# Layer 1 of a two-layer image kernel: five-column sums on VectorE, and the reciprocal on ScalarE

## The edit

VectorE norms each tile into rows padded by two zeros at both ends (GpSimd clears these buffers ahead of layer 1) and sums five columns by three additions over the whole tile: pairs, fours, fives. ScalarE squares x and the sums. TensorE takes the 20-channel sums of both squares; for the denominator these come first, ScalarE copies them out, and one multiplication by the banded matrix (scaled by the counts) sums five columns. ScalarE forms exp(-ln(den)), VectorE improves it by a Newton step with the sign turned, multiplies by the numerator, and subtracts this from x1, read out of PSUM where TensorE has transposed it. GpSimd has no work in the slots of layer 1. The first tile is cut in two units (2 and 6 rows). In the scan, ScalarE's tables are loaded by an instruction of their own, where before a probe activation of one element brought the load about.

The diff, cut to its core (`band_w`, the old matrix for columns, and the semaphores' declarations are left out; UNITS lists the units as tile, first row, end row):

```diff
@@ buffers and banks
+        padded_at = KC * ROWS * PADDED
+        x_pad = [by_rows(conv_out_flat[:, n * padded_at:(n + 1) * padded_at], PADDED) for n in range(2)]
+        x_pairs = by_rows(conv_out_flat[:, 2 * padded_at:3 * padded_at], PADDED)
+        win = [by_rows(conv_in_flat[:, n * KC * TT:(n + 1) * KC * TT], W) for n in range(2)]
+        sq = [by_rows(v, W) for v in (w_out[:].rearrange("p k c -> p (k c)")[:, 0:KC * TT], x_dt[:].rearrange("p u c -> p (u c)"))]
+        recip, newton, ratio = pair_at(conv_in_flat, 2 * KC * TT), pair_at(gate_flat, SUBS * C), pair_at(gate_flat, (SUBS + 2) * C)
+        box_c_sq = pair_at(conv_out_flat, 3 * padded_at)
+        l1_num = [turned[:, 0], turned[:, 1], ring[0]]
+        l1_den = [ring[1], y_sums[:, 1], y_sums[:, 0]]
@@ GpSimd
             ln_root(NSUB - 1)
+            e.wait_ge(y_summed, START + NSUB)
+            e.memset(conv_out_flat[:, 0:3 * padded_at], 0.0).then_inc(l1_padded, 1)
             root(1)
-            def l1_add(q, t, i):
-                total = num_den[q % L1_BUFFERS][:, 0]
-                e.wait_ge(l1_reciprocal, q + 1)
-                e.tensor_tensor(total, total, rec[:, i % 2], ALU.mult).then_inc(l1_terms, 1)
-                e.wait_ge(out_stored[i], START + t * 16)
-                e.wait_ge(l1_terms, q + 1)
-                e.tensor_tensor(out_b[:, i], total, x1_t[q % L1_BUFFERS], ALU.add).then_inc(l1_out, 1)
-            def l1_slot(t, u, i, stages=3, last=False):
-                if stages > 2:
-                    l1_add(t * SUBS + i - 2, t if i >= 2 else t - 1, (i - 2) % SUBS)
-            walk_layer1(l1_slot)
-            end = TILES
-            for i in (SUBS - 2, SUBS - 1):
-                l1_add((end - 1) * SUBS + i, end - 1, i)
@@ TensorE
-            def l1_stage1(q, u, i):
-                e.wait_ge(l1_squared, START + q * 2)
+            def den(q):
+                e.wait_ge(l1_sq_copied, q + 1)
+                e.matmul(l1_den[q % 3][:, 0:C], band_wn, box_c_sq[q % 2], start=True, stop=True).then_inc(l1_den_boxed, 1)
+            def box_c(out, v):
                 for k in range(KC):
-                    mm = e.transpose(proj[0][:, k * P:(k + 1) * P], xg[u][:, k, i * P:(i + 1) * P], ident[:])
-                mm.then_inc(l1_transposed, 1)
-            def l1_stage2(q, i):
-                e.wait_ge(l1_squared, START + q * 2 + 2)
-                e.wait_ge(l1_box_w_read, START + q * 2)
-                for src, band, n in ((xg_t, band_w, 0), (sq_t, band_wn, 1)):
-                    for k in range(KC):
-                        mm = e.matmul(turned[:, n, k * P:(k + 1) * P], src[:, i % 2, k * P:(k + 1) * P], band,
-                                      start=True, stop=True)
-                mm.then_inc(l1_box_w, 1)
-            def l1_stage3(q, i):
-                e.wait_ge(l1_box_w_read, START + q * 2 + 2)
-                e.wait_ge(l1_sums_copied, START + q - 1)
-                for src, n in ((qw, 1), (s2, 0)):
-                    for k in range(KC):
-                        mm = e.matmul(l1_sums(i)[:, n, BAND_LO[k]:BAND_HI[k]], src[:, i % 2, k * P:(k + 1) * P],
-                                      band_c[:, k, 0:BAND_HI[k] - BAND_LO[k]], start=(k == 0), stop=(k == KC - 1),
-                                      skip_group_check=True)
-                e.wait_ge(l1_sums_copied, START + q)
+                    mm = e.matmul(out[:, BAND_LO[k]:BAND_HI[k]], v(k), band_c[:, k, 0:BAND_HI[k] - BAND_LO[k]],
+                                  start=(k == 0), stop=(k == KC - 1), skip_group_check=True)
+                return mm
+            for q in range(NSUB):
+                t, i = q // SUBS, q % SUBS
+                two = slice(i * (BC_ROWS - 2), (i + 1) * (BC_ROWS - 2))
+                unit = t + 1 if t or i else 0
+                def of(v, k):
+                    return v[t % 2][:, k, two].rearrange("p r w -> p (r w)")
+                e.wait_ge(l1_squared, 2 * unit + 2)
+                if q > 2:
+                    e.wait_ge(l1_ratio, q - 2)
+                box_c(l1_den[q % 3], lambda k: of(sq, k)).then_inc(l1_sq_boxed, 1)
+                if q:
+                    den(q - 1)
+                box_c(l1_num[q % 3], lambda k: of(win, k))
+                if q > 1:
+                    e.wait_ge(l1_out, START + q - 1)
                 for k in range(KC):
-                    mm = e.transpose(proj[1][:, k * P:(k + 1) * P], xb[:, k, q * P:(q + 1) * P], ident[:])
+                    mm = e.transpose(proj[q % 2][:, k * P:(k + 1) * P], xb[:, k, q * P:(q + 1) * P], ident[:])
                 mm.then_inc(l1_box_c, 1)
-            def l1_slot(t, u, i, stages=3, last=False):
-                q = t * SUBS + i
-                if i == 0:
-                    e.wait_ge(l1_x_ready, START + t + 1)
-                l1_stage1(q, u, i)
-                if stages > 1:
-                    l1_stage2(q - 1, (i - 1) % SUBS)
-                if stages > 2:
-                    l1_stage3(q - 2, (i - 2) % SUBS)
-            walk_layer1(l1_slot)
-            q = end * SUBS
-            l1_stage2(q - 1, SUBS - 1)
-            l1_stage3(q - 2, SUBS - 2)
-            l1_stage3(q - 1, SUBS - 1)
+            den(NSUB - 1)
@@ ScalarE, in each slot of the scan, twice
-                act(table_probe[:, 0:1], minus_half[:, 0:1], ACT.Exp)
+                e.preload_act_table_set(EXP_TABLES)
@@ ScalarE
-            e.wait_ge(gn_rstd, 2)
+            e.preload_act_table_set(LN_TABLES)
             e.wait_ge(tiny_set, 1)
-            def l1_squares(q, i):
-                e.wait_ge(l1_transposed, START + q + 1)
-                act(xg_t[:, i % 2], proj[0][:, 0:C], ACT.Copy).then_inc(l1_squared, 1)
-                act(sq_t[:, i % 2], proj[0][:, 0:C], ACT.Square).then_inc(l1_squared, 1)
-            def l1_boxes(q, i):
-                e.wait_ge(l1_box_w, q + 1)
-                act(s2[:, i % 2], turned[:, 0, 0:C], ACT.Square).then_inc(l1_box_w_read, 1)
-                act(qw[:, i % 2], turned[:, 1, 0:C], ACT.Copy).then_inc(l1_box_w_read, 1)
-            def l1_x1(q, i):
-                e.wait_ge(l1_box_c, START + q + 1)
-                e.wait_ge(l1_out, START + q + 1 - L1_BUFFERS)
-                act(num_den[q % L1_BUFFERS], l1_sums(i)[:, :, 0:C], ACT.Identity, bias=tiny[:, 0:1])
-                act(x1_t[q % L1_BUFFERS], proj[1][:, 0:C], ACT.Copy).then_inc(l1_sums_copied, 1)
-            def l1_slot(t, u, i, stages=3, last=False):
-                q = t * SUBS + i
-                l1_squares(q, i)
-                if stages > 1:
-                    l1_boxes(q - 1, (i - 1) % SUBS)
-                if stages > 2:
-                    l1_x1(q - 2, (i - 2) % SUBS)
-            walk_layer1(l1_slot)
-            l1_boxes(end * SUBS - 1, SUBS - 1)
-            for i in (SUBS - 2, SUBS - 1):
-                l1_x1((end - 1) * SUBS + i, i)
+            def squares_x(unit):
+                t, lo, hi = UNITS[unit]
+                if t > 1:
+                    e.wait_ge(l1_box_c, (t - 1) * SUBS)
+                e.wait_ge(l1_x_ready, START + unit + 1)
+                act(sq[t % 2][:, :, lo:hi], x_pad[t % 2][:, :, lo:hi, WIN_W // 2:WIN_W // 2 + W], ACT.Square).then_inc(l1_squared, 1)
+            def squares_win(unit):
+                t, lo, hi = UNITS[unit]
+                e.wait_ge(l1_added, 3 * unit + 3)
+                act(win[t % 2][:, :, lo:hi], win[t % 2][:, :, lo:hi], ACT.Square).then_inc(l1_squared, 1)
+            def copy_sq(q):
+                if q > 1:
+                    e.wait_ge(l1_den_boxed, q - 1)
+                e.wait_ge(l1_sq_boxed, q + 1)
+                act(box_c_sq[q % 2], l1_den[q % 3][:, 0:C], ACT.Copy).then_inc(l1_sq_copied, 1)
+            def guess(q):
+                if q > 1:
+                    e.wait_ge(l1_corrected, 2 * q - 2)
+                e.wait_ge(l1_den_boxed, q + 1)
+                act(recip[q % 2], l1_den[q % 3][:, 0:C], ACT.Ln, bias=tiny[:]).then_inc(l1_logged, 1)
+                e.wait_ge(l1_logged, q + 1)
+                act(recip[q % 2], recip[q % 2], ACT.Exp, scale=-1.0).then_inc(l1_reciprocal, 1)
+            for unit in range(2):
+                squares_x(unit)
+                squares_win(unit)
+            for q in range(NSUB):
+                t, i = q // SUBS, q % SUBS
+                copy_sq(q)
+                if q:
+                    guess(q - 1)
+                if i == 1 and t + 1 < TILES:
+                    squares_x(t + 2)
+                if i == 2 and t + 1 < TILES:
+                    squares_win(t + 2)
+            guess(NSUB - 1)
@@ VectorE
-            def l1_norm(t, u):
-                at = t * TT
+            def l1_norm(unit):
+                t, lo, hi = UNITS[unit]
+                if t > 1:
+                    e.wait_ge(l1_added, 3 * (unit - 2) + 3)
+                    e.wait_ge(l1_squared, 2 * (unit - 2) + 2)
                 for k in range(KC):
-                    ins = e.tensor_scalar(xg[u][:, k], xb[:, k, at:at + TT], g_mean[:, k:k + 1], g_rstd[:, k:k + 1],
```

(145 more changed lines are left out.)

## The computation

```
s = box_sum(box_sum(x, 1, w0), 2, w1)
num = box_sum(s * s, 3, w2)
d = box_sum(box_sum(box_sum(x * x, 1, w0), 2, w1), 3, w2)
c0 = box_sum(jnp.ones((x.shape[1],), x.dtype), 0, w0)
c1 = box_sum(jnp.ones((x.shape[2],), x.dtype), 0, w1)
norm = c0[:, None] * c1[None, :]
denum = d * norm[None, :, :, None]
return jnp.nan_to_num(num / denum, nan=FILL)
...
x = x + _L0_conv_ref(_gn(x), ...)
x = x + _L1_conv_ref(_gn(x))
```

## The kernel as it stood

| what | value |
| --- | --- |
| time, median of 3 runs | 800.56 us (800.25 to 839.85) |
| the profiled execution: time, span | 799.97 us, 798.2 us |
| busy over the span: PE, DVE, ACT, POOL | 92%, 88%, 68%, 24% |
| 720 to 740 us (layer 1), busy: PE, DVE, ACT, POOL | 20.00, 17.98, 16.20, 12.13 us |
| granted TensorE clock at 660 to 680, 680 to 700, 720 to 740 us | 0.68, 0.97, 1.00 |
| PE busy at 660 to 680 us | 12.36 us |
| GpSimd's wait for the statistics ahead of layer 1 | 15.0 us |
| ScalarE's probe activations in the scan | 64, 203 ns each |

### Its profile

One profiled execution on the slowest core, in us unless ns is written; L12 is line 12 of the kernel. 1 busy time (PEld: TensorE's weight loads), 2 busy tenths in 40 slices (PEclk: granted clock), 3 DMA queues, 4 the chain that ended last, 5 costly groups with the idle time before them and its releaser, 6 DMA issues.

```text
span 798.2 us, 19210 instructions; the slowest of 8 cores (795.9 to 798.2 us)
## 1 busy us (share of the span) xinstructions
PE 730.6 (92%) x7786; PEld 630.7 (79%) x7786; DVE 698.7 (88%) x1220; ACT 542.3 (68%) x1105; POOL 191.0 (24%) x207
## 2 busy tenths in 40 slices
PE   0299898999999999999999999999989995999995
PEld 0155787888888888888888888888878885999995
DVE  4779799999999999999999999999994644598986
ACT  0243868677787878677777868777676651788884
POOL 2200311122221111112221111111231100356565
PEclk9999899999999999999999999999999997999998
DMA  8900000000000000000000000000000100011111
GB/s 263 280 12 2 1 2 2 1 21 2 22 21 2 21 2 21 2 22 2 21 4 19 21 2 22 1 21 2 21 14 9 41 22 10 26 55 61 60 58 62
DMA packets 18327, 25.06 MB, mean 31 GB/s; under 512 B 3136, under 2 KB 14784, under 8 KB 17856
## 3 DMA queue, kind: packets, MB, share of 16 engines
q1 hardware_dynamic: 18240, 23.84, 9.3%
HBM read 17.54 MB, written 6.29 MB: 30 GB/s over the span
## 4 chain that ended last, share of the span: by engine, by line
issue 44%; PE 30%; POOL 11%; DVE 9%; SPq 3%; ACT 2%; DMA 1%; DVEq 0%; POOLq 0%; ACTq 0%
PE turned L863 6%; POOL a_tri_lo L449 4%; POOL a_tri_hi L449 4%; DVE conv_out L1204 4%; PE ring L873 3%; PE y_sums L873 3%; PE proj L595 3%; PE proj L606 2%; PE proj L545 2%; POOL ln_rs L435 1%; PE proj L854 1%; SPq L382 1%; ACT conv_out L903 1%; PE proj L878 1%; SPq L378 1%
## 5 line engine op out<-in xcount | busy, mean ns | idle before, releaser
L1204 DVE SCALAR_TENSOR_TENSOR conv_out<-conv_in,w_conv,conv_out 128x512 f32<-128x512 f32 x336 | 237.7, 768 | 2.9 <-ACT conv_out L903 2.2
L449 POOL TENSOR_TENSOR a_tri_lo<-a_lo,upto_rel 128x768 fp32r<-128x768 f32 x32 | 47.1, 1473 | 420.0 <-DVE gate L1230 300.6
L606 PE MATMUL proj<-gate,w_out 128*128 128x256 f32 x540 | 121.8, 380 | 0.5 <-DVE xb L1255 0.2
L606 PEld LDWEIGHTS proj<-gate,w_out 128*128 128x128 f32 x540 | 101.1, 190 | 15.1 <-issue 1.6
L903 ACT ACT_TABLE_LOAD x66 | 84.7, 1283 | 2.4 <-PEq L1550 1.3
L903 ACT ACTIVATE gate<-proj 128x512 f32<-128x512 f32 x48 | 28.5, 594 | 66.3 <-PE proj L595 66.3
L903 ACT ACTIVATE y_affine<-turned,chan 128x128 f32<-128x128 f32 x192 | 70.2, 463 | 1.4 <-PE turned L615 1.4
L449 POOL TENSOR_TENSOR a_tri_hi<-a_hi,upto_rel 128x768 fp32r<-128x768 f32 x32 | 47.8, 1495 | 50.0 <-DVE conv_out L1219 47.5
L595 PE MATMUL proj<-xz_hi,w_z_hi 128*128 128x256 f32 x288 | 53.6, 294 | 6.2 <-issue 4.8
L903 ACT ACTIVATE x_d<-conv_out,d_chan 128x128 f32<-128x128 f32 x192 | 59.3, 391 | 0.0
L739 PEld LDWEIGHTS y_sums<-x_dt,mix 64*64 64x64 f32 x1536 | 47.3, 135 | 7.8 <-issue 5.0
(11 more groups left out here) (182 smaller groups left out, 1685.0 us busy)
## 6 DMA issues: line engine op xcount, KB each, us to landing
xb<-in_x SPq DMA_DIRECT2D x8, 768.0 KB, 12.8
out<-gate SPq DMA_DIRECT2D x32, 192.0 KB, 1.9
xres<-in_x SPq DMA_DIRECT2D x15, 384.0 KB, 3.5
gate<-in_w_xbc SPq DMA_DIRECT2D x1, 1152.0 KB, 9.2
conv_out<-in_w_z SPq DMA_DIRECT2D x1, 1152.0 KB, 7.0
w_out<-in_w_out SPq DMA_DIRECT2D x1, 1152.0 KB, 9.6
mix<-in_same_group SPq DMA_DIRECT2D x2, 192.0 KB, 7.6
conv_in<-in_x SPq DMA_DIRECT2D x1, 384.0 KB, 4.4
```

What stands on the lines that cost most here:

```text
L449: e.tensor_tensor(out.rearrange("p (h l) -> p h l", h=HEADS), a.unsqueeze(2).to_broadcast([P, HEADS, CK]), upto_rel[:].unsqueeze(1).to_bro ...
L606: mm = e.matmul(proj[1][:, n * HALF:(n + 1) * HALF], w_out[:, k, m * P:(m + 1) * P], gate[:, h, k], start=(k == 0), stop=(k == ZC - 1))
L1204: e.scalar_tensor_tensor(out=acc, in0=conv_in[:, c, dy:ROWS + dy, dx:dx + W], scalar=w_conv[:, c, tap:tap + 1], in1=acc, op0=ALU.mult, op1 ...
```

## Measured

New time over old: 1.0191, so slower.

The changed kernel took 815.58 us (median of 4 runs, 814.94 to 816.29) against 800.4 us: a ratio of 1.0191, 95% interval 1.0171 to 1.0211. It is slower, by about 2%: the interval leaves open on which side of 2%. One of the four runs of the kernel before, 839.85 us, was in a slower state that executions fall into whatever the kernel, and is left out of the ratio. The profiled execution's slowest core has a span of 814.0 us.

The account below looks back on a forecast made before the run. VectorE was to bound layer 1: 42.5 + 75 us plus 13 us of norm, about 131 us from 672.8 us, then 3 and 2.6 us, ending at 809 to 811 us instead of 798.2 us; predicted 812 us, range 803 to 826.

Parts of the forecast that it names:

- TensorE stops being the limit, at 2.4 us a slot: Layer 1: 15 of TensorE's 30 instructions a slot go, one 384-wide multiplication comes; 2.4 us a slot instead of 3.44 us.
- VectorE at 4.1 us a slot: Layer 1: VectorE becomes the limit with additions, four operations per 128 pixels and the norm, 131 us or 4.1 us a slot.
- From the first norm to the end 136.6 us: Layer 1 to the end: VectorE's 131 us, another 3 us for the last four slots, 2.6 us after the last arithmetic.
- GpSimd's clearing is hidden: Ahead of layer 1: GpSimd's clearing of the buffers fits in its 15 us wait before the statistics.
- Minus 1 us in the scan from the probes: Scan: ScalarE loses 64 probe activations of 0.2 us, mostly off the path, for a gain of 1 us.
- The route to a clear slowdown, 834 us, by a granted clock that falls to the half level: Layer 1: TensorE, busy 60% of a slot, drops to half clock, 4.8 us a slot; slower by over 2% had 0.31.

## Looking back

### Why the prediction was right, and where its sum was off

The forecast was 812 us, 803 to 826 us, most likely within 2%, and the kernel took 815.58 us, 1.9% more (1.7 to 2.1%, so the measurement does not settle whether it is within 2%). The main cause of the slowdown is that VectorE's own work became the limit of layer 1: 4.11 us a slot, where TensorE had set 3.44 us. The number that shows it: with two of VectorE's operations a slot left out (the Newton step, 1.2 us of work) the kernel took 780.87 us, 34.7 us less, while a wide multiplication issued twice, 0.65 us a slot more on TensorE, added only 2.85 us. The Newton step also lies on the way from a slot's result over TensorE and ScalarE back to VectorE; one of the three additions over the tile does not, and leaving that out still took off 12.1 us.

- *TensorE stops being the limit, at 2.4 us a slot.* Right that it stops; the size was low. In the changed kernel it is busy 12.57 to 14.72 us of every 20 us in the middle of layer 1. Those 20 us hold 4.87 slots, so that is 2.6 to 2.7 us a slot at full clock, and 3.0 us in the stretch where the clock fell. Its waits are for VectorE's last operation of a slot.
- *VectorE at 4.1 us a slot.* Right: 16.43 us a tile, 4.11 us a slot. Two terms were off against each other. The four small operations take 2.50 us and not 2.35 us, mostly since the two products that begin with the addition of `tiny`, a small constant, take 613 to 618 ns where I took 560 ns from a row with all tensors in SBUF and a constant as its scalar: 4.8 us more in all. These two read PSUM and take `tiny` as a scalar from memory, one value for each partition. PSUM alone is not the reason, as the subtraction reads it too and takes 558 ns. The scalar may be: layer 0's operations of this kind, with such a scalar and every tensor in SBUF, take 747 ns in the median for 512 elements, where this trace's rows without one (558 ns at 384 elements, 951 ns at 768) lead to an estimate of about 690 ns. No run changed the scalar alone. The additions cost 1.66 to 1.72 us each in place of 1.75 to 1.8 us, as they overlap the next, and the norm 1.37 us a tile in place of 1.6 us: together some 4 us less.
- *From the first norm to the end 136.6 us.* Measured 138.8 us. Most of the missing 2.2 us is the first tile, which is cut in two. From the first norm to the second tile's it takes 7.96 us on VectorE, about 1.6 us more than a whole tile's norm and additions (6.4 us).
- *GpSimd's clearing is hidden.* Right: 4.18 us from 659.28 us, and the norm's root that needs GpSimd comes at 674.28 us.
- *Minus 1 us in the scan from the probes.* This step failed in its size and missed the term beside it. The scan kept its length to 0.1 us (582.7 and 582.5 us from its second slot to layer 1's first norm): ScalarE's 203 ns twice a slot were not on the path. But the change also writes the first table load by hand, behind the wait for the constants, where the automatic one had run in idle time. ScalarE's timeline on one and the same core (start us, us), the kernel before:

```profile
1.28 1.28 ACT L903 ACT_TABLE_LOAD   x1 [1.28 <-PEq L1550]
32.29 0.21 ACT L903 ACTIVATE neg_a<-neg_a 128x12 f32<-128x12 f32 x1 [29.73 <-DMA mix<-in_same_chunk]
32.41 2.11 ACT L903 ACTIVATE w_xbc_hi<-gate 128x2304 fp32r<-128x2304 f32 x1
```

and the changed kernel:

```profile
31.68 1.28 ACT L970 ACT_TABLE_LOAD   x1 [31.68 <-DMA mix<-in_same_chunk]
32.97 0.21 ACT L882 ACTIVATE neg_a<-neg_a 128x12 f32<-128x12 f32 x1
33.09 2.11 ACT L882 ACTIVATE w_xbc_hi<-gate 128x2304 fp32r<-128x2304 f32 x1
```

  From the end of the wait to the split of the weights it is 0.12 us before and 1.41 us after, and the kernel lost 1.1 us of it; with the load moved ahead of the wait it was given back (57.12 to 55.89 us from the constants to the scan's second slot, mean of the cores). The Trainium skill, ScalarE: Activation LUTs, section What ACT_TABLE_LOAD costs, puts a switch of tables at about 1283 ns and a drain of 1380 ns, 2.66 us together. The load's 1.28 us agree; here the next activation starts 1.29 us after the load does, on an engine that stood idle before it, and 1.29 us again in the scan right behind other work (90.51 to 91.80 us on one core), and the measurement decides: 1.3 us and not 2.66 us.
- *The route to a clear slowdown, 834 us, by a granted clock that falls to the half level.* It did happen, in places, and cost at most about 0.5 us. At the start of the slots the clock was at half until about 687 us, and VectorE's first product waited 0.46 us for ScalarE; later it fell once, and VectorE did not wait for it. The changed kernel in three stretches (stretch, its length, busy us of PE, PEld, DVE, ACT, POOL, granted clock, DMA share, GB/s):

```profile
680.00:700.00 20.00, 14.37 (x82) 11.97 (x80) 18.67 (x25) 10.57 (x17) 0.00 (x0) 0.82 0.05 20
...
720.00:740.00 20.00, 13.19 (x85) 10.86 (x85) 18.81 (x26) 10.98 (x18) 0.00 (x0) 1.00 0.14 50
740.00:760.00 20.00, 14.72 (x85) 11.98 (x85) 18.62 (x26) 9.97 (x15) 0.00 (x0) 0.91 0.14 50
```

  and its timeline where the clock fell, the wide multiplication of two slots in a row, with VectorE's first operation of each slot (start us, us):

```profile
740.85 1.75 DVE L1484 TENSOR_TENSOR conv_in<-conv_in,conv_out 128x1536 f32<-128x1536 f32 x1
...
742.26 1.49 PE L844 MATMUL y_sums<-conv_out,xres 128*128 128x384 f32 x2
...
745.02 1.45 DVE L1457 TENSOR_SCALAR conv_out<-xb,g_mean,g_rstd 128x512 f32<-128x512 f32 x3
...
746.33 0.81 PE L844 MATMUL ring<-conv_out,xres 128*128 128x384 f32 x2
...
748.89 1.80 DVE L1467 TENSOR_TENSOR conv_out<-conv_out 128x1584 f32<-128x1584 f32 x1
```

  The wide multiplication takes 1.49 us at the half level (1.2 GHz; granted clock 0.50 from 742.2 to 743.7 us) and 0.81 us at full clock. TensorE had waited 1.89 us for VectorE just ahead of it (and about as long in other slots). The slot at half clock still takes VectorE 4.17 us (740.85 to 745.02 us), as other slots with this addition do. The clock was back at full in the next slot; I had reckoned with a fall that stays.

In the sum: 800.56 + 11.2 for layer 1 - 1 for the scan had given 811 us, set down as 812. Layer 1 brought 2.2 us more, the setup 1.1 us, the scan 0.9 us, and the rest, under 1 us, is probably when the slowest core's input arrived, which no run fixed.

### What to carry to other kernels

When work leaves the engine that limits a stage, count the full slot of the engine that receives it before counting what the first one gains: here TensorE went from 3.44 to about 2.6 us a slot and VectorE to 4.11 us. A refinement step that costs two more operations on the new limit may be the whole difference: with it the change lost 15 us, without it the kernel was 2.4% faster than before. And where table loads are written by hand, the first belongs ahead of the first wait; here that was worth 1.2 us.

### What the runs showed of the hardware

In the kernel before, VectorE's three norms of a tile took 1.46 us where GpSimd was idle (at 672.75 us), and almost twice that where GpSimd worked beside them. Two engines of that kernel, by the timeline (start us, us):

```profile
712.14 2.74 DVE L1461 TENSOR_SCALAR gate<-xb,g_mean,g_rstd 128x512 f32<-128x512 f32 x3
```

```profile
712.31 1.14 POOL L497 TENSOR_TENSOR y<-y,conv_out 128x384 f32<-128x384 f32 x1 [1.30 <-DVE conv_out L1470]
713.60 1.00 POOL L500 TENSOR_TENSOR gate<-y,conv_out 128x384 f32<-128x384 f32 x1
```

One norm of 512 elements takes 447 ns at best, and 1226 ns in the median of the nine in the slots that write the same buffer. With GpSimd idle in the changed kernel the three take 1.45 us in each tile. That is a gain of the change that a row with the old mean (861 ns) hides. The Trainium skill, SBUF — State Buffer, section SBUF: two separate sides, says that VectorE's operations in a two-port mode and GpSimd's take a shared pair of ports in turns, each for a whole instruction; the stretched norms beside GpSimd's additions agree with it, though no run here changed GpSimd's work alone.
